# The last of 64 output stores, issued as one DMA of 120 partitions and one of 8

## The chip, the cores and the metric

The kernel runs on one core of one Trainium2 chip. The metric is device time in microseconds (us) of one execution. Three executions of the kernel before took 655.19, 655.60 and 655.65 us, median 655.6 us.

## The reference

The input `r_x` has shape (2048, 32, 64) and `W` has shape (64, 64), both float32. Each of the 32 rows of a batch entry is projected, and every pair i < j (496 pairs) gives an elementwise product:

```
i_idx, j_idx = jnp.triu_indices(32, k=1)
xw = jnp.einsum('bfe,ed->bfd', x, W)
return xw[:, i_idx, :] * x[:, j_idx, :]      # (2048, 496, 64) float32
```

The output is 260 MB, the input 17 MB, so nearly all of the traffic is stores.

## The kernel before

The batch is cut into 16 tiles `t` of 128 entries, one entry in each SBUF partition. Two tiles (ROWS = 2) share one load of `x`. TensorE transposes pairs of features (line 113) and multiplies by `W` (line 123); ScalarE copies both results out of PSUM (lines 153 and 158). VectorE (line 196) forms the 496 pairs of a tile in 4 chunks of 124 pairs. Chunk `c` goes to the buffer `out_ring[c]`, 124 x 64 x 4 = 31,744 bytes in each partition. A chunk's last product raises `chunk_ready`.

SyncE (SP) does nothing but store. For every tile and chunk, in this order, it waits for `chunk_ready` (line 100) and issues one DMA of 128 partitions from `out_ring[c]` to HBM (line 101), 64 in all. Each raises `stored[c]` by 16 when it has landed. VectorE waits for `stored[c]` of the tile before (line 189) before it overwrites the buffer, so up to four stores are queued at a time. At the end SP waits for the last store of each of the four buffers (lines 104 and 105), and the program ends at the barrier of line 54. The loads of `x` are issued by ScalarE; the last is under way long before the last tile.

The change touches the store of tile 15, chunk 3, and the waits at the end.

Of the kernel before, what the change touches and what calls it, by code (L numbers as in the profile page):

```python
# [8 lines left out]
LANES = 128  # L9
# [2 lines left out]
GROUP = 4  # L12
CHUNKS = 4
XW_PRIME = 4


def pair_pieces(F, chunk_pairs):
# [14 lines left out]
def pairwise_interaction_kernel(nc: bass.Bass, x: bass.AP, W: bass.AP, out: bass.AP):  # L32
# [6 lines left out]
    B, F, E = x.shape  # L39
    PAIRS = F * (F - 1) // 2  # L40
    TILES = B // LANES
# [3 lines left out]
    CHUNK = PAIRS // CHUNKS  # L45
# [6 lines left out]
    out_tiles = out.rearrange("(g p r) q e -> g r p (q e)", p=LANES, r=ROWS)  # L52

    with ExitStack() as ctx:  # L54
        def sb(name, shape):
            return ctx.enter_context(nc.sbuf_tensor(name, shape, F32))
# [4 lines left out]
        def sem(name):  # L61
            return ctx.enter_context(nc.semaphore(name))
# [3 lines left out]
        out_ring = [sb(f"out_ring{n}", [LANES, CHUNK * E]) for n in range(CHUNKS)]  # L66
# [14 lines left out]
        projected = sem("projected")  # L81
        xw_copied = sem("xw_copied")
        chunk_ready = sem("chunk_ready")
        stored = [sem(f"stored{n}") for n in range(CHUNKS)]

        block = ctx.enter_context(nc.Block())

        @block.gpsimd
        def _(pool):
            nc.gpsimd.memset(identity[:], 0.0).then_inc(identity_zeroed, 1)  # L90
            pool.wait_ge(identity_zeroed, 1)
            nc.gpsimd.affine_select(out=identity[:], in_=identity[:], compare_op=ALU.not_equal, fill=1.0,  # L92
                                    base=0, pattern=[[-1, LANES]], channel_multiplier=1).then_inc(identity_ready, 1)

        @block.sync
        def _(sp):
            for t in range(TILES):
                g, r = divmod(t, ROWS)
                for c in range(CHUNKS):
                    sp.wait_ge(chunk_ready, t * CHUNKS + c + 1)  # L100
                    sp.dma_start(out_tiles[g, r, :, c * CHUNK * E:(c + 1) * CHUNK * E],
                                 out_ring[c][:]).then_inc(stored[c], 16)

            for slot in range(CHUNKS):
                sp.wait_ge(stored[slot], 16 * TILES)

        @block.tensor
        def _(pe):
# [7 lines left out]
            def project_group(t, g):  # L116

                pe.wait_ge(xT_copied, t * GROUPS + g + 1)
                pe.wait_ge(xw_copied, XW_PRIME + 2 * (t * GROUPS + g - 1))
                for m in range(HALF):  # L120
# [21 lines left out]
        def _(act):  # L142
# [22 lines left out]

            act.sem_inc(xw_copied, XW_PRIME)
            for t in range(TILES):
# [14 lines left out]
        def _(dve):  # L182
            for t in range(TILES):
                load, r = divmod(t, ROWS)
                buf = load % XBUFS
                for c in range(CHUNKS):
# [4 lines left out]
                    for i, j, n, place in chunks[c]:  # L191
                        if i == 0 and r < len(x_landed[buf]):
                            dve.wait_ge(x_landed[buf][r], 16 * (load // XBUFS + 1))
                        if i % GROUP == 0 and j == i + 1:
                            dve.wait_ge(xw_copied, XW_PRIME + 2 * (t * GROUPS + i // GROUP + 1))  # L195
                        last = nc.vector.tensor_tensor(  # L196
# [24 lines left out]
```

## Time and profile before

| | us |
|---|---|
| median of three runs | 655.6 |
| the profiled execution, whole | 655.56 |
| the profiled execution, its span | 653.8 |
| VectorE busy | 570.5 (87%) |
| TensorE matmul busy | 209.3 (32%) |
| ScalarE busy | 101.8 (16%) |
| store queue q1, share of the 16 DMA engines' span | 92.4% |

The span runs from the first to the last instruction; 1.8 us of the execution lie outside it. All places in time below are microseconds from the start of the span. The profile counts the packets of all 16 DMA engines together: a packet stands in the stretch in which it starts, with its whole duration, so a short stretch can show a share above 1.

### The profile page before, as it was taken

The page shows a single profiled execution, that of the slowest core. Times are in us where ns is not written, and L with a number is a line of the kernel's source. Part 1 is how long each engine was busy: PE and PEld are TensorE (multiplying, and loading weights), DVE is VectorE, ACT ScalarE, POOL GpSimd, SP SyncE. Part 2 cuts the span into 40 slices and gives each one's busy share as a digit, 9 for nine tenths or more (in the row PEclk, how much of TensorE's full clock was granted, in tenths as well). Part 3 has the DMA queues.
Part 4 walks back from the last instruction along what each step waited for, and adds up shares of the span by engine and source line. Part 5 has one row for each costly group of instructions (what it writes and reads, how often), then busy time and mean ns, then how long its engine had stood idle before and what let it go on. Part 6 is the DMA issues. An engine that isn't in the chain of part 4 may idle for free.

```text
span 653.8 us, 3891 instructions
## 1 busy us (share of the span) xinstructions
PE 209.3 (32%) x1280; PEld 157.5 (24%) x1280; DVE 570.5 (87%) x544; ACT 101.8 (16%) x385; POOL 0.7 (0%) x6
## 2 busy tenths in 40 slices
PE   5936080805208052080520806134070613200000
PEld 4734060603206041060410605023050502200000
DVE  3999999999699996999879999998999999899920
ACT  3412030302103030030300303021030302100000
POOL 0000000000000000000000000000000000000000
DMA  8999999999999999999999999999999999999995
GB/s 333 403 432 433 435 437 432 431 435 417 427 435 434 434 427 432 435 433 435 417 432 432 435 435 433 434 435 433 433 432 435 423 427 429 435 435 435 431 427 239
DMA packets 10828, 277.00 MB, mean 424 GB/s; under 512 B 1344, under 2 KB 1344, under 8 KB 1344
## 3 DMA queue, kind: packets, MB, share of 16 engines
q1 hardware_dynamic: 9216, 260.05, 92.4%
q10 hardware_dynamic: 1600, 16.81, 6.3%
q8 instruction: 5, 0.08, 0.0%
q14 instruction: 7, 0.06, 0.0%
HBM read 16.81 MB, written 260.05 MB: 423 GB/s over the span
## 4 chain that ended last, share of the span: by engine, by line
DMA 60%; DVE 33%; issue 2%; PE 0%; ACTq 0%; DVEq 0%; ACT 0%
DMA out_dram<-out_ring 59%; DVE out_ring L196 33%; DMA x_sb<-in_x_dram 1%; ACTq L162 0%; PE xw_bank L123 0%; PE xT_ps L113 0%; DVEq L54 0%; ACT xw_sb L158 0%; DVEq L195 0%
## 5 line engine op out<-in xcount | busy, mean ns | idle before, releaser
L196 DVE TENSOR_TENSOR out_ring<-xw_sb,x_sb 128x256 f32<-128x256 f32 (+27 forms) x544 | 570.5, 1123 | 54.8 <-DMA out_dram<-out_ring 44.5
L123 PE MATMUL xw_bank<-W_sb,xT_sb 64*128 64x64 f32 x1024 | 138.9, 429 | 343.9 <-ACT xT_sb L153 341.9
L123 PEld LDWEIGHTS xw_bank<-W_sb,xT_sb 64*128 64x128 f32 x1024 | 118.1, 320 | 382.4 <-issue 355.7
L153 ACT COPY xT_sb<-xT_ps 128x256 f32<-128x256 f32 x128 | 48.1, 376 | 379.7 <-DVE out_ring L196 336.3
L113 PE MATMUL xT_ps<-identity,x_sb 128*128 128x128 f32 x256 | 83.7, 442 | 7.3 <-DMA x_sb<-in_x_dram 7.3
L158 ACT COPY xw_sb<-xw_bank 128x128 f32<-128x128 f32 x256 | 55.6, 270 | 74.3 <-PE xw_bank L123 74.3
L113 PEld LDWEIGHTS xT_ps<-identity,x_sb 128*128 128x128 f32 x256 | 39.4, 209 | 20.3 <-DMA x_sb<-in_x_dram 7.3
L153 ACT ACT_TABLE_LOAD x1 | 1.3, 1283 | 5.1 <-issue 5.1
L92 POOL TENSOR_SCALAR_AFFINE_SELECT identity<-identity 128x128 f32<-128x128 f32 x1 | 0.3, 294 | 0.2 <-POOL identity L90 0.2
L90 POOL MEMSET identity<- 128x128 f32 x1 | 0.2, 205 | 0.3 <-POOLq L209 0.3
L209 POOL MEMSET const-bfloat16-1.0<- 128x1 bf16 x1 | 0.1, 102 | 0.0
L209 POOL MEMSET const-uint8-127<- 128x1 uint8 x1 | 0.1, 102 | 0.0
L209 POOL MEMSET const-float32-0.0<- 128x1 f32 x1 | 0.1, 99 | 0.2 <-issue 0.2
L209 POOL MEMSET const-float32-1.0<- 128x1 f32 x1 | 0.1, 99 | 0.0
## 6 DMA issues: line engine op xcount, KB each, us to landing
out_dram<-out_ring SPq DMA_DIRECT2D x64, 3968.0 KB, 29.0
x_sb<-in_x_dram ACTq DMA_DIRECT2D x6, 2048.0 KB, 19.9
x_sb<-in_x_dram ACTq DMA_DIRECT2D x4, 1024.0 KB, 11.5
W_sb<-in_W_dram ACTq DMA_DIRECT2D x2, 16.0 KB, 2.1
```

The lines of the kernel that those rows point to most:

```text
L90: nc.gpsimd.memset(identity[:], 0.0).then_inc(identity_zeroed, 1)
L92: nc.gpsimd.affine_select(out=identity[:], in_=identity[:], compare_op=ALU.not_equal, fill=1.0, base=0, pattern=[[-1, LANES]], channel_mul ...
L113: last = nc.tensor.transpose(xT_ps[g % 2][:, m, :], two, identity[:])
L123: last = nc.tensor.matmul(xw_ps[g % 2][odd][:, m, :], xT_sb[g % 2][rows, m, :], W_sb[rows, :], start=True, stop=True)
L153: nc.scalar.copy(xT_sb[g % 2][:], xT_ps[g % 2][:]).then_inc(xT_copied, 1)
L158: nc.scalar.copy(xw_sb[t % 2][:, g * GROUP + odd:(g + 1) * GROUP:2, :], xw_ps[g % 2][odd]).then_inc(xw_copied, 1)
L196: last = nc.vector.tensor_tensor(slot[:, place:place + n, :], xw_sb[t % 2][:, i:i + 1, :].to_broadcast([LANES, n, E]), x_sb[buf][:, r, j:j ...
L209: nc = _bacc.Bacc("TRN2", target_bir_lowering=False, num_devices=1)
```

## The change

The store of tile 15, chunk 3, becomes two DMAs that SP issues one after the other: partitions 0 to 119, which raise `stored[3]`, and partitions 120 to 127, which raise a new semaphore `rest_stored`. SP waits for that one too at the end. The other 63 stores stay as they were.

```diff
+BULK = 120
...
+        rest_stored = sem("rest_stored")
...
                 for c in range(CHUNKS):
                     sp.wait_ge(chunk_ready, t * CHUNKS + c + 1)
-                    sp.dma_start(out_tiles[g, r, :, c * CHUNK * E:(c + 1) * CHUNK * E],
-                                 out_ring[c][:]).then_inc(stored[c], 16)
+                    if t == TILES - 1 and c == CHUNKS - 1:
+
+                        sp.dma_start(out_tiles[g, r, 0:BULK, c * CHUNK * E:(c + 1) * CHUNK * E],
+                                     out_ring[c][0:BULK, :]).then_inc(stored[c], 16)
+                        sp.dma_start(out_tiles[g, r, BULK:LANES, c * CHUNK * E:(c + 1) * CHUNK * E],
+                                     out_ring[c][BULK:LANES, :]).then_inc(rest_stored, 16)
+                    else:
+                        sp.dma_start(out_tiles[g, r, :, c * CHUNK * E:(c + 1) * CHUNK * E],
+                                     out_ring[c][:]).then_inc(stored[c], 16)
 
             for slot in range(CHUNKS):
                 sp.wait_ge(stored[slot], 16 * TILES)
+            sp.wait_ge(rest_stored, 16)
```

## Rows read from the trace of the kernel before

**Rows 1.** The page's chain of work that ended last, by engine.

```profile
DMA 60%; DVE 33%; issue 2%; PE 0%; ACTq 0%; DVEq 0%; ACT 0%
```

**Rows 2.** SP's waits: who waited for whom, us in total, times, longest.

```profile
SPq L101 <- DVE out_ring L196: 602.5, 64, 18.3
SPq L105 <- DMA out_dram<-out_ring: 27.7, 2, 18.3
```

**Rows 3.** The stores of line 101: ns min/median/max, first and last start, then issue to landing.

```profile
L101 SPq DMA_DIRECT2D out_dram<-out_ring x64: 332/332/371, 19.0 to 625.3; - x64
...
DMA to landing us min/median/max: 17.2/29.0/34.7
```

**Rows 4.** Line 105, the final waits, in the same columns.

```profile
L105 SPq EVENT_SEMAPHORE  x2: 17/22/27, 643.9 to 653.3; - x2
```

**Rows 5.** Timeline: start, us, the last VectorE group and the last issue.

```profile
615.79 9.46 DVE L196 TENSOR_TENSOR out_ring<-xw_sb,x_sb 128x256 f32<-128x256 f32 x16 [0.56 <-DMA out_dram<-out_ring]
...
625.27 0.33 SPq L101 DMA_DIRECT2D out_dram<-out_ring  x1
```

**Rows 6.** DMA queue of the stores: packets, MB, share of 16 engines' span.

```profile
q1 hardware_dynamic: 9216, 260.05, 92.4%
```

**Rows 7.** Stretches: length, engines' busy time (none but DVE), PEclk, DMA share, GB/s.

```profile
600.00:620.00 20.00, 0.00 (x0) 0.00 (x0) 18.81 (x17) 0.00 (x0) 0.00 (x0) 1.00 1.00 432
620.00:640.00 20.00, 0.00 (x0) 0.00 (x0) 5.24 (x12) 0.00 (x0) 0.00 (x0) 1.00 1.00 432
640.00:645.20 5.20, 0.00 (x0) 0.00 (x0) 0.00 (x0) 0.00 (x0) 0.00 (x0) 1.00 0.92 397
645.20:647.00 1.80, 0.00 (x0) 0.00 (x0) 0.00 (x0) 0.00 (x0) 0.00 (x0) 1.00 0.54 229
647.00:650.45 3.45, 0.00 (x0) 0.00 (x0) 0.00 (x0) 0.00 (x0) 0.00 (x0) 1.00 0.13 55
650.45:653.80 3.35, 0.00 (x0) 0.00 (x0) 0.00 (x0) 0.00 (x0) 0.00 (x0) 1.00 0.04 19
```

**Rows 8.** Packets starting in 645.2:653.8, 647:653.8, 650.45:653.8; those under 512 B are completions.

```profile
DMA packets 37, 0.67 MB, mean 78 GB/s; under 512 B 16, under 2 KB 16, under 8 KB 16
DMA packets 12, 0.25 MB, mean 37 GB/s; under 512 B 4, under 2 KB 4, under 8 KB 4
DMA packets 3, 0.06 MB, mean 19 GB/s; under 512 B 1, under 2 KB 1, under 8 KB 1
```

**Rows 9.** Packets starting in 645.7:645.85, 649.2:649.35 and 650.3:650.45.

```profile
DMA packets 4, 0.10 MB, mean 635 GB/s; under 512 B 1, under 2 KB 1, under 8 KB 1
DMA packets 3, 0.06 MB, mean 423 GB/s; under 512 B 1, under 2 KB 1, under 8 KB 1
DMA packets 1, 0.00 MB, mean 0 GB/s; under 512 B 1, under 2 KB 1, under 8 KB 1
```

**Rows 10.** Stretches of the last two data packets and the last completion, columns as before.

```profile
650.48:651.65 1.17, 0.00 (x0) 0.00 (x0) 0.00 (x0) 0.00 (x0) 0.00 (x0) 1.00 0.06 27
651.65:652.82 1.17, 0.00 (x0) 0.00 (x0) 0.00 (x0) 0.00 (x0) 0.00 (x0) 1.00 0.06 27
...
652.80:652.90 0.10, 0.00 (x0) 0.00 (x0) 0.00 (x0) 0.00 (x0) 0.00 (x0) 1.00 0.01 0
```

## The prediction

> **What bounds the kernel now.** I began with the chain of work that ended last: 60% of it is DMA and 33% VectorE [rows 1], and it ends in the last store. So the next view is the end of the span. VectorE is done at 625.25 and SP issues the last store at 625.27, in 0.33 us [rows 5]; from there on nothing but stores runs. SP then only waits, 27.7 us in its final waits [rows 2]. The last wait but one is over at 643.9 (chunk 2 of the last tile has landed), the last at 653.3 [rows 4]. The end is therefore set by the DMA engine that finishes the last store latest, and by no instruction.
>
> The third view is the DMA traffic by stretches. Until 640 all 16 engines are busy (share 1.00, 432 GB/s); then the share falls to 0.92, 0.54, 0.13 and 0.04 [rows 7]. The engines do not stop together. Each store posts 16 completions, one from each engine, and packet counts show when: from 645.2 on all 16 completions of the last store are still to come, from 647 on only 4, and from 650.45 on one [rows 8]. The first comes between 645.7 and 645.85, the last but two between 649.2 and 649.35, the last but one between 650.3 and 650.45 [rows 9], and the last at 652.8 to 652.9 [rows 10]. In the last 2.4 us before that one engine works alone: the two data packets left after 650.45 follow each other, each alone at 27 GB/s [rows 8, 10].
>
> One packet is one partition's row of 31,744 bytes: 9216 packets in 64 stores are 144 a store, 128 rows and 16 completions [rows 6]. So an engine has 8 rows of a store. By the share, 0.924 x 16 x 653.8 us over 8192 rows is 1.18 us a row; 8 rows are 9.44 us, which is the 9.4 us between the two final waits of rows 4. The late engine is not slow at the end. It started its last 8 rows 2.4 us after the next latest, because it was already behind.
>
> **The change part by part.** *Removed:* one store of 128 rows as 16 x 8. *Added:* a store of 120 rows and one of 8. 120 is 15 x 8, so the natural division is 15 engines with 8 rows each and a sixteenth with none. The other 8 rows divide as one row each on 8 of the engines. No row of this trace shows a store of another height than 128, nor which engine is late by number, so both are assumptions here.
>
> [...]
>
> Sum, if the late engine is the one left without rows. Its 9.44 us of the last chunk go; what it still has, chunk 2, landed at 643.9 and does not matter. Next late is the engine whose completion came at 650.37 (middle of its stretch). If it gets one of the 8 single rows, which 8 of the 15 do, it ends at 650.37 + 1.18 = 651.55, and the gain is 652.85 - 651.55 = 1.3 us. If it gets none, the next latest, 649.27, may get one and ends at 650.45, so the end is about 650.4 and the gain 2.4 us. As 8 of 15 is over half, I take 1.3 us and keep 2.4 us as the other end.
>
> *The second issue* costs SP 0.33 us [rows 3], at 625.6, while 28 us of stores lie ahead of it in the queue (chunk 2 alone lands 18.6 us later); nothing is queued behind it on SP but the final waits. Cost 0; without that cover, 0.33 us. *The added wait* is one more instruction of 17 to 27 ns [rows 4] after the last landing, where only the barrier stands behind it: 0.02 us. VectorE, ScalarE and TensorE have no work left at that point, and no buffer is reused, so nothing else moves.
>
> *What cannot be read from this trace* is the rate at which 15 engines fetch 8 rows each of a 120-row store. From below: a row takes its 1.18 us, no loss. From above: two engines that read from the same part of SBUF share its rate, and each row takes 2.36 us; 8 rows cost 9.44 us more. The nearest rows are those of the 128-row stores, at 432 GB/s with all 16 engines busy [rows 7], so I take no loss, and keep the upper end for the range.
>
> Profiled execution: 655.56 - 1.3 + 0.02 = 654.3 us. The profiled execution and the median of the runs (655.6) agree within 0.05 us, so the same figure stands for both.
>
> **The rivals.** *Slower: the engines collide in SBUF.* In a store of 128 rows every engine keeps its own rate, 27 GB/s alone at the end [rows 10] and 432/16 = 27 in company [rows 7], so the division of 128 rows lets no two engines hinder each other. A division of 120 rows by 15 need not have that property. Then pairs of engines share a source and their 8 rows take up to twice as long. It decides as soon as a doubled engine ends after 652.85. The 12 engines that are done before 647.0 [rows 8] would end at 655.2 (645.75 + 9.44) to 656.4, a loss of 2.4 to 3.6 us, and the single rows, doubled as well where several are fetched from the same 8 partitions, add 1.2 to 2.4 us: 658 to 661.6, middle about 660. Worst, the engine of 650.37 is doubled and takes its single row too: 660.99, +8.1 us, 663.7. For it speaks that nothing here shows how the rows are dealt; against it, that engines are up to 7 us apart, so that not all pairs meet.
>
> [...]
>
> *No gain: the late engine keeps its rows.* If the idle engine is another one, or the 120 rows are dealt over 16 engines with 7 or 8 each, the late engine still has 7 to 9 rows. With 8 rows the time is the old one, 655.6; with a single row on top 652.85 + 1.18, 656.8; with 7, 654.4. For it speaks that the trace gives no engine its number, and 15 of the 16 keep rows; against it, that no engine but one is so late at the end, and nothing says that the skipped one is drawn at random. This is also the case in which the change does not do what it says.
>
> **How the numbers follow.** The late engine is left out and nobody collides: 0.51, of which 0.27 with the extra row on the next latest (654.3) and 0.24 without (653.2); own range 652.9 to 654.6. The engines collide: 0.34 (658 to 663.7). The late engine keeps its rows: 0.15 (654.4 to 656.8). A measurement of this kernel tells 0.2%, 1.3 us, from no change, so the 654.3 lies on the edge: I count 0.16 of its 0.27 as faster. Faster 0.24 + 0.16 = 0.40; same 0.11 + 0.14 = 0.25; slower 0.34 + 0.01 = 0.35. The range runs from 652.9 (653.2 less the 0.3 us between runs) to 661, which leaves out the upper third of the collision case, about 0.12, and little below.
>
> **What the profile after would show.** Right: 15 completions or fewer from the 120-row store's data, the last at 650.4 to 651.6, and rows still at 1.18 us (27 GB/s an engine); the end moves with it, and before 640 nothing differs. The collision would show as rows of up to 2.36 us and a DMA share that stays near 1 while the rate drops well below 432 GB/s after 635. The kept-rows case would show the old end, two data packets alone after 650.45. I would be wrong altogether if the 120-row store ran on far fewer engines: with 8 of them each would have 15 rows, 17.7 us.

## The result: slower by 1.3%

The changed kernel takes 663.9 us (median of six runs, 662.1 to 664.7) against 655.6 us: ratio 1.0126, 95% interval 1.0116 to 1.0136. The forecast was 654.3 us, the range 652.9 to 661.0. Its profiled execution took 663.73 us, with a span of 661.8 us against 653.8.

Up to 635 us the two traces agree: VectorE is busy for 570.7 us (570.5 before), and the last chunk is issued at 625.1 (625.3 before). All of the loss lies in the drain of the queue. First the store queue of the kernel after, from the third part of the page, to be held against [rows 6]:

```profile
q1 hardware_dynamic: 9223, 260.05, 92.2%
```

Seven packets more for the same bytes. The last chunk now posts 15 + 8 completions where it posted 16, so the 120 rows did run on 15 engines and the 8 rows on 8. Next the same stretches as in [rows 7], and the last three packets, of the kernel after (length, engines, clock, DMA share, GB/s):

```profile
600.00:620.00 20.00, 0.00 (x0) 0.00 (x0) 18.82 (x18) 0.00 (x0) 0.00 (x0) 1.00 1.00 432
620.00:640.00 20.00, 0.00 (x0) 0.00 (x0) 5.04 (x11) 0.00 (x0) 0.00 (x0) 1.00 1.00 394
640.00:645.20 5.20, 0.00 (x0) 0.00 (x0) 0.00 (x0) 0.00 (x0) 0.00 (x0) 1.00 0.87 201
645.20:647.00 1.80, 0.00 (x0) 0.00 (x0) 0.00 (x0) 0.00 (x0) 0.00 (x0) 1.00 1.16 353
647.00:650.45 3.45, 0.00 (x0) 0.00 (x0) 0.00 (x0) 0.00 (x0) 0.00 (x0) 1.00 0.81 202
650.45:653.80 3.35, 0.00 (x0) 0.00 (x0) 0.00 (x0) 0.00 (x0) 0.00 (x0) 1.00 0.62 180
653.80:657.00 3.20, 0.00 (x0) 0.00 (x0) 0.00 (x0) 0.00 (x0) 0.00 (x0) 1.00 0.28 99
657.00:661.80 4.80, 0.00 (x0) 0.00 (x0) 0.00 (x0) 0.00 (x0) 0.00 (x0) 1.00 0.05 20
...
657.40:658.60 1.20, 0.00 (x0) 0.00 (x0) 0.00 (x0) 0.00 (x0) 0.00 (x0) 1.00 0.06 26
658.60:659.77 1.17, 0.00 (x0) 0.00 (x0) 0.00 (x0) 0.00 (x0) 0.00 (x0) 1.00 0.06 27
659.77:660.95 1.18, 0.00 (x0) 0.00 (x0) 0.00 (x0) 0.00 (x0) 0.00 (x0) 1.00 0.06 27
```

Divide the rate by the busy engines. Before 620 it is 432 / 16 = 27 GB/s. From 640 to 645.2 the engines are nearly as busy as before (0.87 against 0.92), but move 201 GB/s instead of 397: 201 / (0.87 x 16) = 14.4 GB/s for each busy engine, about half of the rate. At that rate a row of 31,744 bytes takes 2.2 us on average, where it took 1.18. Busy is not the same as moving.

At the end one engine again works alone, and at full rate. Which rows are these? The packets that start after 657.2 in the kernel after:

```profile
DMA packets 6, 0.10 MB, mean 21 GB/s; under 512 B 3, under 2 KB 3, under 8 KB 3
```

They are three rows and three completions; the first completion is another engine's. Packet by packet in the trace, where each row starts as the one before it ends, the last engine writes 8 rows of 1.18 us without a break, a completion, one more row and a completion. So the engine that ends last has nine rows of the last chunk, not none. Nine rows are 10.6 us; counted back from 660.98, it began the last chunk at 650.4. The late engine of the kernel before began at 643.5 and ended at 652.84 (between 652.8 and 652.9 in [rows 10]). Of the 8.14 us by which the end moved, 1.18 us are the ninth row and 6.96 us are a late start, because the engine's chunk 2 took longer. Of the eight rows of that chunk, which took 1.18 us each before, the first four still did. Each of the last four is the only row that starts in one of these stretches of the kernel after, so that share x 16 x 0.10 us is how long it lasted:

```profile
638.50:638.60 0.10, 0.00 (x0) 0.00 (x0) 0.00 (x0) 0.00 (x0) 0.00 (x0) 1.00 1.29 317
640.60:640.70 0.10, 0.00 (x0) 0.00 (x0) 0.00 (x0) 0.00 (x0) 0.00 (x0) 1.00 2.96 317
645.36:645.46 0.10, 0.00 (x0) 0.00 (x0) 0.00 (x0) 0.00 (x0) 0.00 (x0) 1.00 1.50 317
647.75:647.85 0.10, 0.00 (x0) 0.00 (x0) 0.00 (x0) 0.00 (x0) 0.00 (x0) 1.00 1.63 317
```

That is 2.1, 4.7, 2.4 and 2.6 us.

The final waits of the kernel after (us in total, times, longest), where before stood [rows 2]:

```profile
SPq L114 <- DMA out_dram<-out_ring: 33.4, 1, 33.4
...
SPq L115 <- DMA out_dram<-out_ring: 1.1, 1, 1.1
```

SP waits 33.4 us for `stored`, and then 1.1 us for `rest_stored`: the single row of the same engine. The added wait itself is not the loss, it only shows the ninth row.

### The profile page after: what moved, and what is told of

It reads as the page before. It is cut to its first block, busy times and chain, and to the rows that moved or that the text cites. A ratio compares the mean times of both kernels' runs of the same rounds, so it can differ in the third digit from the quotient of the medians.

```text
span 661.8 us, 3892 instructions
## 1 busy us (share of the span) xinstructions
PE 209.4 (32%) x1280; PEld 157.6 (24%) x1280; DVE 570.7 (86%) x544; ACT 101.9 (15%) x385; POOL 0.7 (0%) x6
## 3 DMA queue, kind: packets, MB, share of 16 engines
q1 hardware_dynamic: 9223, 260.05, 92.2%
## 4 chain that ended last, share of the span: by engine, by line
DMA 59%; DVE 33%; issue 2%; PE 0%; ACTq 0%; DVEq 0%; ACT 0%
DMA out_dram<-out_ring 58%; DVE out_ring L206 33%; DMA x_sb<-in_x_dram 1%; ACTq L172 0%; PE xw_bank L133 0%; PE xT_ps L123 0%; DVEq L55 0%; ACT xw_sb L168 0%; DVEq L205 0%
## 5 line engine op out<-in xcount | busy, mean ns | idle before, releaser
L206 DVE TENSOR_TENSOR out_ring<-xw_sb,x_sb 128x256 f32<-128x256 f32 (+27 forms) x544 | 570.7, 1126 | 54.3 <-DMA out_dram<-out_ring 43.9
```

What stands on the lines that cost most here:

```text
L206: last = nc.vector.tensor_tensor(slot[:, place:place + n, :], xw_sb[t % 2][:, i:i + 1, :].to_broadcast([LANES, n, E]), x_sb[buf][:, r, j:j ...
```

## Experiments

One theory stood at the start, T: the 120-row store makes engines fetch from the same part of SBUF at the same time, which halves them and holds up the late engine, and the late engine is not the one left out. Four rivals stand against it: the late engine is left out after all, so that its ninth row is no part of the loss (R1); the loss comes from the second DMA as such (R2), from the division by 15 (R3), or from the rows' places in HBM (R4). In the code cuts, "..." marks lines that are left out; where the cut is not against the kernel before, the text says so.

**Two DMAs of all 128 partitions.**

```diff
...
+    if t == TILES - 1 and c == CHUNKS - 1:
+        cut = c * CHUNK * E + 116 * E
+        sp.dma_start(out_tiles[g, r, :, c * CHUNK * E:cut], out_ring[c][:, 0:116 * E]).then_inc(stored[c], 16)
+        sp.dma_start(out_tiles[g, r, :, cut:(c + 1) * CHUNK * E], out_ring[c][:, 116 * E:]).then_inc(rest_stored, 16)
...
+sp.wait_ge(rest_stored, 16)
```

> The last chunk as two DMAs of 128 partitions each, 116 and 8 pairs wide. Two DMAs, two semaphores and the added wait, but all 128 partitions in each. T: no engine collides, each has 8 rows of 29,696 and 8 of 2,048 bytes: 655.6 to 656.0. Rival R2 (two DMAs cost by themselves): 657 or more.

Measured: 655.95 us, ratio 1.0003 (0.9994 to 1.0013). A second DMA, its semaphore and its wait cost nothing that can be measured. From 640 to 645.2 it moved 414 GB/s at a share of 0.96, again 27 GB/s for a busy engine. R2 falls.

**Only the 120-partition store.** The cut is against the changed kernel.

```diff
-    sp.dma_start(out_tiles[g, r, BULK:LANES, c * CHUNK * E:(c + 1) * CHUNK * E],
-                 out_ring[c][BULK:LANES, :]).then_inc(rest_stored, 16)
...
-sp.wait_ge(rest_stored, 16)
```

> Only the 120-partition store of the last chunk; the other 8 partitions of that chunk are left unwritten, and the second DMA is gone. T: the engines share SBUF read rate in the 120-row store, the late engine keeps 8 rows of it and is held up in its chunk 2: the changed kernel's 663.9 less one row, 662.7. Rival R2 (the second DMA is what costs): 655.6 or 653.2. Rival R1 (late engine left out, loss by collisions of others alone): about 658 to 660.

Measured: 663.3 us (660.6 to 663.5), ratio 1.0117 (1.0101 to 1.0134). The loss is there without the second DMA. The runs scatter more than those of the kernel before, and one in four came out 2.7 us shorter. The profiled one was that run; its stretch from 640 to 645.2 reads 0.86 and 201 GB/s, as in the changed kernel. In its trace the late engine's chunk 2 is done at 648.6, not 650.4, so the scatter lies in how long that engine is held up; why it varies is not shown.

**112 and 16 partitions.** The cut is against the changed kernel.

```diff
-BULK = 120
+BULK = 112
```

> The last chunk as stores of 112 and 16 partitions: both divide by 16, so no engine is left out and each has 7 rows and then 1. Theory T (in any store of other than 128 partitions two engines fetch from the same part of SBUF and hold each other up, the late engine too): 659 to 664, with rows of about 2.4 us. Rival R3 (a division by 15, odd as it is, is what is slow): 655.6 to 656.

Measured: 662.6 us (658.8 to 663.8), ratio 1.0091 (1.0055 to 1.0126). Both DMAs run on 16 engines (q1 has 9232 packets, 16 more than before), none is left out, and the loss is nearly the same. R3, the odd division by 15, falls. The stretch from 640 to 645.2 of this run:

```profile
640.00:645.20 5.20, 0.00 (x0) 0.00 (x0) 0.00 (x0) 0.00 (x0) 0.00 (x0) 1.00 1.01 305
```

That is 18.9 GB/s for a busy engine, 1.7 us a row on average, so T's rows of about 2.4 us were not the rule here. The late engine was held up as long all the same: it is done with chunk 2 at 650.4, as in the changed kernel. It then has 7 rows and one, not 8 and one, and the profiled execution is 1.2 us shorter, 662.5 against 663.7 us.

**Eight probes after the end of the work.**

```diff
+last = out_tiles[TILES // ROWS - 1, ROWS - 1]
+at = slice((CHUNKS - 1) * CHUNK * E, CHUNKS * CHUNK * E)
+sp.dma_start(last[0:LANES, at], out_ring[3][:]).then_inc(probed, 16)               # line 109
+sp.wait_ge(probed, 16)
+sp.dma_start(last[0:120, at], out_ring[3][0:120, :]).then_inc(probed, 16)          # line 111
...
+sp.dma_start(last[0:16, at], out_ring[3][0:16, :]).then_inc(probed, 16)            # line 113
+sp.dma_start(last[0:64:4, at], out_ring[3][0:16, :]).then_inc(probed, 16)          # line 115
+sp.dma_start(last[0:64:4, at], out_ring[3][0:64:4, :]).then_inc(probed, 16)        # line 117
+sp.dma_start(last[0:32:4, at], out_ring[3][0:32:4, :]).then_inc(probed, 16)        # line 119
+sp.dma_start(last[120:128, at], out_ring[3][120:128, :]).then_inc(probed, 16)      # line 121
+sp.dma_start(last[0:64, at], out_ring[3][0:64, :]).then_inc(probed, 16)            # line 123
```

> After the last chunk has landed, SP issues eight more stores from the same buffer, one at a time, each after the last has landed: 128 rows; 120 rows; 16 rows of neighbouring partitions (0 to 15); the same 16 rows to HBM rows four apart; 16 partitions four apart (0, 4, .. 60) to these HBM rows; 8 partitions four apart (0 to 28); 8 neighbours (120 to 127); 64 rows (0 to 63). Issue to landing is a fixed part, about 2 us, and the rows. T, with four neighbours and those 32 further on fetched at the rate of one engine: rows take 9.4; 18.9; 4.7; 4.7; 2.4; 1.2; 4.7; 9.4 us. Rival R4 (the collision is on the HBM side, by the distance of the rows written): the third and fourth differ, the fourth and fifth agree. Rival R3 (only the division by 15 is slow): all but the second take 1.2 us a row of one engine: 9.4; above 9.4; 1.2; 1.2; 1.2; 1.2; 1.2; 4.7.

SP's waits in this run; each of the lines that issue a probe first waits for the probe before it, and line 54 (11.0 us) waits for the last:

```profile
SPq L113 <- DMA out_dram<-out_ring: 20.1, 1, 20.1
SPq L54 <- DMA out_dram<-out_ring: 11.0, 1, 11.0
SPq L111 <- DMA out_dram<-out_ring: 10.5, 1, 10.5
SPq L117 <- DMA out_dram<-out_ring: 5.9, 1, 5.9
SPq L115 <- DMA out_dram<-out_ring: 5.9, 1, 5.9
SPq L123 <- DMA out_dram<-out_ring: 5.8, 1, 5.8
SPq L119 <- DMA out_dram<-out_ring: 3.5, 1, 3.5
SPq L121 <- DMA out_dram<-out_ring: 2.2, 1, 2.2
```

The probes added 376 rows and 111 completions to q1 (9703 packets against 9216), as many completions as 16, 15, 16, 16, 16, 8, 8 and 16 engines post. For the 128 rows SP waited 10.5 us, 9.4 for eight rows and 1.1 fixed (about 2 had been expected; in the trace of the kernel before, the 16 KB loads of `W` land 2.1 us after their issue). Less 1.1, in the order of the probes: 9.4, 19.0, 4.8, 4.8, 2.4, 1.1, 4.7 and 9.9 us, T's list to within half a microsecond. Sixteen engines with one row each take 4.8 us when the partitions are neighbours, 2.4 us when they are four apart over 64 partitions, and eight engines 1.1 us when they are four apart over 32. Moving the HBM rows apart changed nothing (5.9 and 5.9), so R4 falls. The same run by stretches, the probes in order (length, engines, clock, DMA share, GB/s):

```profile
654.00:663.80 9.80, 0.00 (x0) 0.00 (x0) 0.00 (x0) 0.00 (x0) 0.00 (x0) 1.00 0.97 415
665.00:684.10 19.10, 0.00 (x0) 0.00 (x0) 0.00 (x0) 0.00 (x0) 0.00 (x0) 1.00 0.89 199
685.50:690.50 5.00, 0.00 (x0) 0.00 (x0) 0.00 (x0) 0.00 (x0) 0.00 (x0) 1.00 0.94 102
...
702.60:703.90 1.30, 0.00 (x0) 0.00 (x0) 0.00 (x0) 0.00 (x0) 0.00 (x0) 1.00 0.45 195
```

The probes of 128 and 120 rows differ by 6% in bytes and by a factor of two in rate (415 and 199 GB/s). The 16 neighbours move at 102 GB/s at a share of 0.94, 4 x 26: sixteen engines got the rate of four. Eight partitions four apart move at 27 GB/s an engine (195 / (0.45 x 16)).

In this run a row took 4.8 us where T has four engines share one engine's rate, 2.4 us where it has two and 1.1 us where it has one. Partitions four apart did not slow each other over 32 partitions (1.1 us) and did over 64 (2.4 us). That the partner of a partition is the one exactly 32 further on is T's assumption: no probe shows it by itself, but all eight times follow from it to within half a microsecond.

**Which engine is late.** Behind the whole last store, n more rows go to a scratch tensor. They fall on n engines (the queue has 2n packets more, n rows and n completions), and if the late one is among them its tail has a ninth row. One edit, with n from 8 down to 1:

```diff
...
+    if t == TILES - 1 and c == CHUNKS - 1:
+        sp.dma_start(scratch[0:n, :], out_ring[c][120:120 + n, :]).then_inc(rest_stored, 16)
...
+sp.wait_ge(rest_stored, 16)
```

Eight rows: 

> The last store stays whole (128 partitions); behind it stands one more small store of 8 rows (partitions 120 to 127) into a scratch tensor, so 8 engines get a ninth row. Theory T: the late engine of the kernel before is one of the 8 engines that an 8-partition store uses, it gets the ninth row after all others are done, and the time rises by one row, 1.2 us, to 656.8. Rival R1: the late engine is the sixteenth, which the 8-row store does not use; then nothing changes, 655.6, and the loss of the changed kernel has no ninth row in it. Rival R2: a second store costs something by itself (issue, completion, wait) whatever engine it falls on: up to 2 us more than T says.

Seven rows: 

> As the run with 8 extra rows, but 7 (partitions 120 to 126). If the late engine is the eighth of the eight, it gets no extra row: 655.6 and the old tail. If it is one of the first seven: 656.8. By R1 655.6 here as well as with 8 rows.

One row: 

> The last store whole, and one extra row (partition 120) into a scratch tensor, which goes to one engine, the first. With 8 and with 7 extra rows the time rose by 1.2 us, so the late engine is one of the first seven. If it is the very first: 656.9 again. If not: 655.7.

Three rows: 

> As before with 3 extra rows (partitions 120 to 122), on the first three engines. If the late engine is the first, second or third: 656.9; if it is the fourth to seventh: 655.7.

Five rows: 

> The last store whole and 5 extra rows (partitions 120 to 124), on the first five engines. Seven extra rows made the end 1.2 us later, three did not, so the late engine is the fourth to seventh. Fourth or fifth: the late engine's tail has a ninth row and the profiled execution is about 656.9. Sixth or seventh: 8 rows, 655.9.

Four rows: 

> The same with 4 extra rows (partitions 120 to 123), on the first four engines. Fourth: a ninth row on the late engine, 656.9. Otherwise 8 rows, 655.9.

Measured: 8 rows 656.96 us, ratio 1.0019 (1.0010 to 1.0029); 7 rows 657.04, 1.0019 (1.0009 to 1.0028); 3 rows 655.94 and 1 row 655.97, both 1.0002 (0.9992 to 1.0011); in one run each 5 rows 657.44, half a microsecond more than expected, and 4 rows 655.93. Packets starting after 652.2, with 5 and then with 4 extra rows, show why:

```profile
DMA packets 4, 0.06 MB, mean 8 GB/s; under 512 B 2, under 2 KB 2, under 8 KB 2
```

```profile
DMA packets 1, 0.00 MB, mean 0 GB/s; under 512 B 1, under 2 KB 1, under 8 KB 1
```

With 4 extra rows the late engine has one completion left, as in [rows 10]; with 5 it has two completions, the second behind an extra row. The rows of 1, 3 and 4 miss it and those of 5, 7 and 8 hit it, so if extra rows fall on the engines in order, the late engine is the fifth. That order is an assumption; what the counts show is that four rows miss the late engine and five hit it, and "the fifth" is meant so from here on. R1 falls: the store of 120 partitions did not spare the late engine, which has nine rows of the last chunk in the changed kernel, and the 8-row store hits it (656.96 us).

**The changed kernel, after chunk 2 has landed.** The cut is against the changed kernel.

```diff
     if t == TILES - 1 and c == CHUNKS - 1:
+        sp.wait_ge(stored[c - 1], 16 * TILES)
```

> The changed kernel, with SP waiting for chunk 2 of the last tile to land before it issues the stores of 120 and 8 partitions. T (the late engine was held up while it still stored chunk 2, by engines that had gone on to the 120-row store): chunk 2 lands at 643.9 from the start of the span, as in the kernel before, and the last chunk, now from a common start, takes the 18.9 us of the colliding probe and up to 4.7 us for the single rows: 668 to 670. If chunk 2 lands late (650 or so) without the overlap, T is wrong in this step.

Measured: 671.3 us in one run, span 669.3, 1.3 us above the expected range. SP's waits:

```profile
SPq L103 <- DMA out_dram<-out_ring: 28.3, 1, 28.3
SPq L113 <- DMA out_dram<-out_ring: 19.8, 1, 19.8
SPq L114 <- DMA out_dram<-out_ring: 4.2, 1, 4.2
```

The new wait (line 103) is over at 644.0, where chunk 2 also landed in the kernel before [rows 4]. Without the overlap the late engine is not held up in chunk 2; with it, it was, by 7.0 us. The 120 rows then take 20.6 us from issue to landing, as the probe foretold (20.1), and the single rows another 4.2. The packets that start between 645 and 662 also bear on how the 120 rows are dealt:

```profile
DMA packets 106, 3.33 MB, mean 196 GB/s; under 512 B 1, under 2 KB 1, under 8 KB 1
```

One of the 15 engines is done with its 8 rows in this time, at 654.9; all the others end after 662. What follows from that is an estimate, as no trace shows which engine has which rows. If each engine has 8 neighbouring partitions and T's partners are the right ones, those of the twelfth, 88 to 95, are the only ones whose partners 32 further on or back are not in the store: they are 120 to 127. That gives one engine that is not held up, as measured. In the changed kernel the same estimate gives the late engine's partitions, if they are 16 to 19 (the last run below) and 48 to 51, to the third and the seventh engine of the 120-row store as well; that it was these two that held it up is not shown.

**The late engine relieved.**

```diff
...
+    cut = 108 * E
+    base = c * CHUNK * E
+    sp.dma_start(out_tiles[g, r, :, base:base + cut], out_ring[c][:, 0:cut]).then_inc(stored[c], 16)
+    for j in range(4):
+        for first in range(0, LANES, 16):
+            rows = slice(first + j, first + 16, 4)
+            sp.dma_start(out_tiles[g, r, rows, base + cut:base + CHUNK * E], out_ring[c][rows, cut:]).then_inc(rest_stored, 16)
...
+sp.wait_ge(rest_stored, 16 * 32)
```

> The last chunk with the late engine, now known as the fifth, relieved: one store of 128 partitions with 108 of the 124 pairs, and the last 16 pairs of every partition (4,096 bytes) in 32 stores of 4 partitions, which run on the first four engines. The fifth engine has 13% less to move, 1.2 us, and the first four, which are some 5 us ahead, 3.8 us more. Theory E (the engine is what is late): 654.5. Theory P (its part of SBUF is what is late: whoever fetches the fifth engine's partitions, that part gives the bytes of one engine's rate and was busy to the end, so nothing can be taken off it): 655.7 to 656.2.

Measured: 660.6 us, ratio 1.0075 (1.0061 to 1.0089), outside both theories, and for another reason. The 32 small stores in this run (ns min/median/max, first and last start):

```profile
L110 SPq DMA_DIRECT2D out_dram<-out_ring x32: 577/784/1292, 626.0 to 655.9; - x32
```

SP needs 0.58 to 1.29 us for each, not the 0.33 us of [rows 3], and issues the last at 655.9, after the whole of the kernel before had ended. The run is bound by SP. The large store landed 27.6 us after its issue at 625.6, at 653.2, where the last store of the kernel before landed at 653.3 [rows 4]; so as it ran, the relief gained the large store next to nothing of the 1.2 us either. With the small stores spread over the whole end, the run decides nothing between E and P.

**The late engine's partitions.** In the probe of 128 rows no engine held another up (415 GB/s at a share of 0.97, 27 GB/s for a busy engine), although 16 rows of neighbouring partitions got the rate of four engines. So the estimate for the dealing of 128 rows is one group of four neighbours and its partners to each engine; dealt in order, the fifth has 16 to 19. No trace shows that dealing itself.

```diff
...
+    if t == TILES - 1 and c == CHUNKS - 1:
+        sp.dma_start(scratch[0:4, :], out_ring[c][16:20, :]).then_inc(rest_stored, 16)
...
+sp.wait_ge(rest_stored, 16)
```

> The last store whole and 4 extra rows on the first four engines, as in the run before with partitions 120 to 123 (655.9), but taken from partitions 16 to 19, which by the dealing of 128 rows are fetched by the fifth engine, the late one. Theory P (its part of SBUF gives one engine's rate, and is busy to the end): the extra rows, fetched by engines that are done early, are taken out of the late engine's rate, and the end comes 4 rows, 4.7 us, later: 660.4. Theory E (only the engine is late, its partitions have rate to spare): 655.9.

Measured: 658.6 us (658.1 to 658.7), ratio 1.0043 (1.0026 to 1.0059), 2.8 us later. Four rows of partitions 120 to 123 had cost nothing (655.93). So engines that are done early do slow the late one, through its partitions: E falls, and the choice of partitions 16 to 19 is borne out: they share a rate with those that the late engine fetches. But 2.8 us are less than the 4.7 of P: some of the rate of these partitions, 1.9 us' worth, was to be had beside the late engine. Four stretches of this run, in each of which a single row starts (share x 16 x the length is how long it lasted), first an extra row, then the late engine's last three:

```profile
645.97:646.06 0.09, 0.00 (x0) 0.00 (x0) 0.00 (x0) 0.00 (x0) 0.00 (x0) 1.00 2.41 353
649.60:649.70 0.10, 0.00 (x0) 0.00 (x0) 0.00 (x0) 0.00 (x0) 0.00 (x0) 1.00 1.33 317
651.74:651.84 0.10, 0.00 (x0) 0.00 (x0) 0.00 (x0) 0.00 (x0) 0.00 (x0) 1.00 1.46 317
654.08:654.18 0.10, 0.00 (x0) 0.00 (x0) 0.00 (x0) 0.00 (x0) 0.00 (x0) 1.00 1.10 317
```

The first extra row took 3.5 us, and in that time the late engine's rows still took 1.18 us each. Its last three, beside the three other extra rows, took 2.1, 2.3 and 1.8 us: 15, 14 and 18 GB/s, against the 27 of [rows 10].

## Why the prediction was wrong

*What bounds the kernel* held: the end is set by one late DMA engine, 2.4 us behind the next, and by no instruction. One reading in it was wrong. The completion between 645.7 and 645.85 is not the first; five stand before it, from 645.3 on. The packets of the kernel before that start between 645.2 and 645.6:

```profile
DMA packets 10, 0.16 MB, mean 397 GB/s; under 512 B 5, under 2 KB 5, under 8 KB 5
```

*The costs of the second issue and of the added wait*, nothing and 0.02 us, held (the run with two DMAs of 128 partitions). The 0.33 us that SP was to need for the second issue did not: it took 1.21 us in the kernel after. Right behind the 120 rows with no earlier store queued, in the run that waited for chunk 2, it took 0.29 us:

```profile
L107 SPq DMA_DIRECT2D out_dram<-out_ring x1: 1206/1206/1206, 625.5 to 625.5; - x1
```

```profile
L106 SPq DMA_DIRECT2D out_dram<-out_ring x1: 293/293/293, 644.4 to 644.4; - x1
```

The stores ahead of it in the queue covered it, as the prediction said.

*The division*, 15 engines with 8 rows and 8 with one, held (9223 packets).

*"If the late engine is the one left without rows"* failed. No run shows the term of -1.3 us that the sum has for it: 4 extra rows miss the late engine and 5 hit it, and in the changed kernel it kept its 8 rows of the last chunk and got a ninth. That alone is +1.2 us in place of -1.3, the "kept rows" rival with its 656.8.

*"I take no loss"* for the rate of a 120-row store is the step that cost most, 7.0 us. The nearest rows were those of the 128-row stores, but they show that dealing and no other, and the text itself said that a 120-row store need not have their property. The runs show 19.0 us for 120 rows, 2.4 us for each of an engine's eight, against 9.4 for 128.

*The collision rival* had the mechanism and the sign, and its mark in the profile came: a share near 1 at a rate well below 432 GB/s. Its lower end does not follow from its own terms: 658 leaves out the single rows, which add 1.2 us at the least, and takes the wrong first completion; with both put right it is 645.3 + 9.44 = 654.7, a loss of 1.9 us, and with the row 658.7. Its middle, 660, and its worst, 663.7, were worked out from engines that end their own last rows late. That the worst meets the measured time is luck: it doubles the rows of the engine that was done at 650.37, and the engine that ended last is another, whose last rows all took 1.18 us. The rival missed where the loss comes in: the early engines, already on the 120-row store, take the rate of partitions from which the late engine still has rows of chunk 2 to fetch. The term that should have stood there is 7.0 us, on the one engine that had no slack, and with the ninth row it gives 655.56 + 6.96 + 1.18 = 663.70, the profiled 663.73. Both terms are read from that trace, so the sum only divides the loss; what bears it out is that the hold-up goes when the overlap goes, and the ninth row when 112 and 16 partitions leave 7 rows and one. As the two rivals that were priced apart came together, the upper end of 661.0 was too low.

What stays open: why the fifth engine is behind at all, and whether a store that relieves it could gain part of the 2.4 us. The relief that was tried was bound by its issues, and no version here beats the kernel before.

## What to carry to other kernels

The probe of 120 partitions kept the engines nearly as busy as that of 128 (share 0.89 against 0.97) and moved 199 GB/s, not 415; that it deals the partitions out in another way is the estimate of why. Read rate over busy engines, not the busy share. Before a tail is cut by sparing an engine, find out which one is late, by giving extra rows to more and more engines, and check that its partitions are not what is late: here four rows of them, fetched by other engines, cost 2.8 us. If the last store must be split, cut it by columns, with all 128 partitions in each part: that cost nothing here (655.95 us against 655.76).

## What the runs showed that was not expected

An early engine can delay a late one across stores: packets of chunk 2 took up to 4.7 us, four times their 1.18, when engines ahead of it had gone on to the next store, and chunk 2 was done at 650.4; without that overlap it landed at 644.0. Sharing is not always an exact half: four extra rows from the late engine's partitions cost 2.8 us, not 4.7. And a store issued right behind another, with earlier stores still in the queue, took SP 1.17 to 1.33 us whatever its shape (1.25 us for the second DMA of 128 partitions), against 0.33 us for the 4 MB stores of [rows 3]. In the run with 32 small stores the first thirteen took 1.23 to 1.29 us each, and the last sixteen, when most engines were done with the large store (8 of its 128 rows start after 646.6), 0.58 to 0.64. Why is not shown.
